# Turning the row maxima with a plain matmul, a full-height low-rank matmul in the first block, and another order of loads in the opening

## The edit

The maxima of a step are turned by a matmul with the maxima as weights and the identity as data, into 32-bit PSUM, where they were turned by a transpose into 16-bit PSUM. l1b and bzl grow to 128 rows, zeroed by GpSimd, and the first block's low-rank matmul reads all of them; the other blocks' read rows 0 to 16. The semaphore clears are dealt out to five engines. Raw weights get four buffers; their loads begin when the third quarter of the first x tile has landed, and the second x tile's load when the fourth has. VectorE takes tile 0's statistics before the first four splits, evicts tile 0's turns after them, and takes tile 1's statistics before the other four. ScalarE runs one square root ahead of the first tile. The load of abf waits for five splits, not eight.

```diff
@@ -175,7 +175,7 @@
         xnT = sb("xnT", [128, KT, TOKC], BF16, XB)
 
         ffw0 = sb("ffw0", [128, 2, 4, 2048], U8, TB)
-        rawl = sb("rawl", [128, 2, 1024], I32, TB + 16384)
+        rawl = sb("rawl", [128, 4, 1024], I32, TB + 16384)
         abf = sb("abf", [128, KT, 17], BF16, TB + 16384)
         tl = sb("tl", [128, 2, 512], F32, TB + 18432)
         xrl = sb("xrl", [128, 4, 512], F32, TB + 24576)
@@ -183,7 +183,7 @@
         xt1 = sb("xt1", [128, 4096], F32, TB + 49152)
         xns = sb("xns", [128, 4096], BF16, TB + 65536)
         scl = sb("scl", [128, 512], F16, TB + 73728)
-        bzl = sb("bzl", [17, 512], BF16, TB + 74752)
+        bzl = sb("bzl", [128, 512], BF16, TB + 74752)
 
         ring = sb("ring", [128, 48, 512], BF16, TB)
         wraw = sb("wraw", [128, 2, 2048], F32, TB + 49152)
@@ -210,7 +210,7 @@
         sc = sb("sc", [128, 2, 512], F16, TB + 63488)
         xr = sb("xr", [128, 3, 512], F32, TB + 65536)
         fy = sb("fy", [128, 2, 512], F32, TB + 71680)
-        l1b = sb("l1b", [17, TOKC], BF16, TB + 75776)
+        l1b = sb("l1b", [128, TOKC], BF16, TB + 75776)
         mx = sb("mx", [128, 2, 128], BF16, TB + 79872)
 
         ident = sb("ident", [128, 128], BF16, TB + 80384)
@@ -220,7 +220,7 @@
         lsc = sb("lsc", [17, 1], F32, TB + 80960)
         stats = sb("stats", [128, 8, 6], F32, TB + 80992)
         mv = sb("mv", [128, 2], F32, TB + 81184)
-        lnc = sb("lnc", [128, 4], F32, TB + 81216)
+        lnc = sb("lnc", [128, 5], F32, TB + 81216)
         rstd, std, epsc = lnc[:, 0:2], lnc[:, 2:3], lnc[:, 3:4]
         ogl = sb("ogl", [128, 2, 128], BF16, TB + 81248)
 
@@ -267,9 +267,10 @@
         s_wst = [sem("wst0"), sem("wst1")]
         s_abf = sem("abf")
         s_ones = sem("ones")
+        s_lz = sem("lz")
         s_l1 = sem("l1")
         s_l1e = sem("l1e")
-        s_rl = [sem("rl0"), sem("rl1")]
+        s_rl = [sem(f"rl{i}") for i in range(4)]
         s_raw = [sem("raw0"), sem("raw1")]
         s_dq = sem("dq")
         s_fr = sem("fr")
@@ -305,8 +306,8 @@
         s_fs = [sem("fs0"), sem("fs1")]
 
         nc.all_engine_barrier()
-        for s_ in sems:
-            nc.sync.sem_clear(s_)
+        for i, s_ in enumerate(sems):
+            [nc.sync, nc.scalar, nc.vector, nc.tensor, nc.gpsimd][i % 5].sem_clear(s_)
         nc.all_engine_barrier()
 
         def oct_free(e, o):
@@ -377,6 +378,9 @@
                 e.dma_start(out=out_rows(u), in_=xrl[:, u % 4, :]).then_inc(s_yl[u % 4], 16)
 
             for m in range(MT):
+                if m == 1:
+
+                    e.wait_ge(s_x[0][3], 16)
                 if m >= 2:
                     e.wait_ge(s_xn, 2 * (m - 1))
                     e.wait_ge(s_cp, m - 1)
@@ -685,7 +689,7 @@
                 e.wait_ge(s_t1, u + 1)
                 if m == 0:
                     e.wait_ge(s_bz[nb % 2], 32 * ((nb - 1) // 2 + 1))
-                e.matmul(pd[u % 3][:, :], l1b[:, m * 128:(m + 1) * 128], bz[:, nb % 2, :],
+                e.matmul(pd[u % 3][:, :], l1b[0:17, m * 128:(m + 1) * 128], bz[:, nb % 2, :],
                          start=True, stop=True, skip_group_check=True).then_inc(s_l2, 1)
 
             def scores(H):
@@ -703,10 +707,12 @@
                 ins.then_inc(s_A, 1)
 
             def turn_max(H):
+
+
                 hh = H % 2
                 e.wait_ge(s_mx, H + 1)
-                e.transpose(ps[:, hh * 1024:hh * 1024 + 64].bitcast(BF16), mx[:, hh, :],
-                            ident).then_inc(s_mt, 1)
+                e.matmul(ps[:, hh * 1024:hh * 1024 + 128], mx[:, hh, :], ident,
+                         start=True, stop=True, skip_group_check=True).then_inc(s_mt, 1)
 
             def scores_t(H):
                 g, hh = divmod(H, 2)
@@ -814,8 +820,8 @@
 
             def split_0(n):
 
-                e.wait_ge(s_rl[n % 2], 16 * (n // 2 + 1))
-                src = rawl[:, n % 2, :].bitcast(U8)[:, 0:4096:4]
+                e.wait_ge(s_rl[n % 4], 16 * (n // 4 + 1))
+                src = rawl[:, n % 4, :].bitcast(U8)[:, 0:4096:4]
                 e.tensor_scalar(ffw0[:, n // 4, n % 4, 0:1024], src, 4, None,
                                 ALU.logical_shift_right)
                 e.tensor_scalar(ffw0[:, n // 4, n % 4, 1024:2048], src, 15, None,
@@ -844,8 +850,9 @@
             def lora_evict(m):
                 if m == 0:
                     e.wait_ge(s_cst, 64)
+                    e.wait_ge(s_lz, 2)
                 e.wait_ge(s_l1, m + 1)
-                e.tensor_scalar(l1b[:, m * 128:(m + 1) * 128], ps[0:17, 1536:1664], lsc[:, 0:1],
+                e.tensor_scalar(l1b[0:17, m * 128:(m + 1) * 128], ps[0:17, 1536:1664], lsc[:, 0:1],
                                 None, ALU.mult).then_inc(s_l1e, 1)
 
             def scale_0(u):
@@ -865,13 +872,15 @@
                 e.tensor_tensor(tl[:, u % 2, :], ps[:, b * 512:(b + 1) * 512], tl[:, u % 2, :],
                                 ALU.add).then_inc(s_t2, 1)
 
+            tile_stats(0)
             for n in range(4):
                 split_0(n)
-            tile_stats(0)
+            tile_evict(0)
+            tile_stats(1)
             for n in range(4, 8):
                 split_0(n)
-            for m in range(MT + 2):
-                if 1 <= m <= MT:
+            for m in range(1, MT + 2):
+                if 2 <= m <= MT:
                     tile_evict(m - 1)
                 if m >= 2:
                     scale_0(m - 2)
@@ -936,7 +945,7 @@
                 e.wait_ge(s_mt, H + 1)
                 if H >= 2:
                     e.wait_ge(s_B, H - 1)
-                mt = ps[p0:p0 + 64, hh * 1024:hh * 1024 + 64].bitcast(BF16)
+                mt = ps[p0:p0 + 64, hh * 1024:hh * 1024 + 128]
                 e.tensor_copy(mts[p0:p0 + 64, :], mt).then_inc(s_r, 1)
 
             def scale(u):
@@ -999,10 +1008,11 @@
             e.dma_start(out=mask, in_=maskin).then_inc(s_cst, 16)
             e.dma_start(out=bvs, in_=bvin).then_inc(s_cst, 16)
             e.dma_start(out=lsc, in_=lscin).then_inc(s_cst, 16)
+
+            e.wait_ge(s_eps, 1)
+            e.activation(lnc[:, 4:5], epsc, AF.Sqrt)
             for m in range(MT):
                 e.wait_ge(s_st, 3 * m + 2)
-                if m == 0:
-                    e.wait_ge(s_eps, 1)
                 e.activation(std, mv[:, 1:2], AF.Sqrt, bias=epsc,
                              scale=1.0 / (XS * XS)).then_inc(s_sq, 1)
                 e.wait_ge(s_rs, m + 1)
@@ -1065,15 +1075,26 @@
 
         def pool_prog(e):
             e.memset(epsc, EPS / (XS * XS)).then_inc(s_eps, 1)
+            e.memset(l1b, 0.0).then_inc(s_lz, 1)
+            e.memset(bzl, 0.0).then_inc(s_lz, 1)
+
+            def raw_load_0(n):
+                if n >= 4:
+                    e.wait_ge(s_dq, n - 3)
+                e.dma_start(out=rawl[:, n % 4, :],
+                            in_=qt[n * 128:(n + 1) * 128, :]).then_inc(s_rl[n % 4], 16)
+
+
+            e.wait_ge(s_x[0][2], 16)
             for n in range(8):
-                if n >= 2:
-                    e.wait_ge(s_dq, n - 1)
-                e.dma_start(out=rawl[:, n % 2, :],
-                            in_=qt[n * 128:(n + 1) * 128, :]).then_inc(s_rl[n % 2], 16)
+                raw_load_0(n)
+            e.wait_ge(s_lz, 2)
             e.dma_start(out=bzl[0:16, :], in_=lorabt[:, 0:512]).then_inc(s_bzl, 16)
             e.dma_start(out=bzl[16:17, :], in_=zrin[:, 0:512]).then_inc(s_bzl, 16)
+            e.wait_ge(s_dq, 5)
+            e.dma_start(out=abf.rearrange("p k r -> p (k r)"), in_=aaug).then_inc(s_abf, 16)
+
             e.wait_ge(s_dq, 8)
-            e.dma_start(out=abf.rearrange("p k r -> p (k r)"), in_=aaug).then_inc(s_abf, 16)
 
             def octet(o):
                 a = (o + 4) % 6
```

## The computation

```python
# x (1, 16384, 4096); EMB 4096, 32 query heads and 8 key/value heads of D = 128
xn = (x - mean(x)) / sqrt(var(x) + 1e-5)
q = einsum('bse,edh->bsdh', xn, Wq) + bq
k = repeat(einsum('bse,edh->bsdh', xn, Wk) + bk, 4, axis=-1)
v = repeat(einsum('bse,edh->bsdh', xn, Wv) + bv, 4, axis=-1)
scores = einsum('bsdh,bseh->bsde', q, k) / sqrt(D)     # 128 x 128 for each token
attn = softmax(scores, axis=-1)
out = einsum('bsde,bseh->bsdh', attn, v).reshape(x.shape)
W = stack([qweight >> 4, qweight & 15], -1).reshape(4096, 4096) * scales[:, None] + zeros[:, None]
ffn = einsum('bsi,oi->bso', xn, W) + 2.0 * (xn @ lora_A.T) @ lora_B.T
result = x + out + ffn
```

## Where the time went without the edit

| what | value |
|---|---|
| time, median of 3 runs | 2062.49 us (2061.92 to 2077.55) |
| profiled execution, time | 2072.12 us |
| profiled execution, span of the slowest core | 2070.6 us (others from 2044.0) |
| TensorE busy | 1924.0 us, 93% |
| VectorE, ScalarE, GpSimd busy | 967.5, 454.7, 613.0 us |
| chain that ended last, by engine | PE 82%, DMA 10%, DVE 4% |

### Its profile

How to read it: one execution, slowest core, us unless ns; L and a number is a source line. 1 busy time by engine, 2 the same in 40 slices (tenths; PEclk the granted TensorE clock), 3 DMA queues, 4 the chain that set the end, 5 groups by cost and what they waited for, 6 DMA issues and landing times.

```text
span 2070.6 us, 38852 instructions; the slowest of 8 cores (2044.0 to 2070.6 us)
## 1 busy us (share of the span) xinstructions
PE 1924.0 (93%) x13696; PEld 887.1 (43%) x13696; DVE 967.5 (47%) x1366; ACT 454.7 (22%) x498; POOL 613.0 (30%) x583
## 2 busy tenths in 40 slices
PE   0899969999897999999999999999999999999996
PEld 0565424344343444444444444444444443444442
DVE  3677322132342102221466567666666665656541
ACT  1556100000010110000233333333333332323320
POOL 1111100000000000000343445554654564565654
PEclk9899978889998999999999999999999999999998
DMA  5666873947889333421344355545555555455444
GB/s 168 214 212 207 173 209 118 197 128 167 232 272 267 113 102 118 144 78 56 103 130 143 116 149 161 151 131 176 161 152 161 158 151 173 137 164 176 147 145 153
DMA packets 192237, 326.66 MB, mean 158 GB/s; under 512 B 75954, under 2 KB 103986, under 8 KB 180658
## 3 DMA queue, kind: packets, MB, share of 16 engines
q1 hardware_dynamic: 146400, 280.84, 44.1%
q0 software_dynamic: 5264, 29.64, 7.2%
q10 hardware_dynamic: 40386, 13.69, 2.8%
HBM read 253.33 MB, written 87.82 MB: 165 GB/s over the span
## 4 chain that ended last, share of the span: by engine, by line
PE 82%; DMA 10%; DVE 4%; issue 1%; POOL 1%; ACT 1%; SPq 0%; POOLq 0%; ACTq 0%; DVEq 0%
PE pd L674 34%; PE ps L616 21%; PE ps L638 8%; PE ps L596 5%; PE ps L699 4%; PE pa L744 3%; DMA vd<-stg 2%; PE ps L724 2%; DMA kd<-stg 2%; PE ps L583 2%; DMA out<-fy 1%; DMA rawl<-qt 1%; DMA wraw<-wq 1%; PE pd L533 1%; DVE mx L930 1%
## 5 line engine op out<-in xcount | busy, mean ns | idle before, releaser
L674 PE MATMUL pd<-ffw,xnT 128*128 128x512 fp8e4 x3584 | 845.6, 383 | 0.4 <-DVE tt L955 0.4
L616 PE MATMUL ps<-ring,xnT 128*128 128x512 bf16 x2048 | 474.4, 398 | 21.0 <-DVE stg L798 20.0
L674 PEld LDWEIGHTS pd<-ffw,xnT 128*128 128x128 bf16 x3584 | 319.6, 98 | 362.8 <-issue 13.4
L930 DVE TENSOR_REDUCE mx<-ps 128x8 bf16<-128x1024 f32 x256 | 312.9, 1222 | 216.6 <-PE ps L699 215.2
L1040 ACT ACTIVATE et<-ps 128x1024 bf16<-128x1024 f32 x256 | 262.1, 1024 | 683.4 <-PE ps L724 683.4
L616 PEld LDWEIGHTS ps<-ring,xnT 128*128 128x128 bf16 x2048 | 207.5, 101 | 287.4 <-issue 120.2
L638 PE MATMUL ps<-xnT,ring 128*128 128x512 bf16 x1024 | 225.7, 383 | 26.7 <-ACT stg L1027 15.5
L798 DVE TENSOR_TENSOR stg<-ps,bias 128x512 bf16<-128x512 f32 x64 | 44.0, 691 | 379.2 <-PE ps L616 339.6
L1152 POOL TENSOR_TENSOR qbd<-qst,mask 128x512 bf16<-128x512 bf16 x128 | 134.6, 1052 | 276.1 <-PE ps L724 275.7
L1152 POOL TENSOR_TENSOR kbd<-kst,mask 128x512 bf16<-128x512 bf16 x128 | 140.5, 1097 | 113.9 <-PE ps L699 106.5
L1160 POOL TENSOR_TENSOR xr<-xr,tt 128x512 f32<-128x512 f32 x112 | 145.0, 1295 | 86.6 <-DVE tt L955 85.9
(11 more groups left out here) (64 smaller groups left out, 1226.6 us busy)
## 6 DMA issues: line engine op xcount, KB each, us to landing
wraw<-wq SPq DMA_DIRECT2D x64, 1024.0 KB, 7.2
xt<-xin SPq DMA_DIRECT2D x64, 512.0 KB, 6.3
raw<-qt SPq DMA_DIRECT2D x56, 512.0 KB, 4.8
xr<-xin SPq DMA_DIRECT2D x112, 256.0 KB, 3.5
out<-xr SPq DMA_DIRECT2D x112, 256.0 KB, 2.7
fy<-out SPq DMA_DIRECT2D x75, 256.0 KB, 3.7
out<-fy SPq DMA_DIRECT2D x75, 256.0 KB, 3.7
od<-avs ACTq DMA_DIRECT2D x512, 18.0 KB
```

The lines of the kernel that those rows point to most:

```text
L616: ins = e.matmul(ps[:, mm * 512:(mm + 1) * 512], xnT[:, k, m * 128:(m + 1) * 128], ring[:, (oo + 4) % 6 * 8 + kk, :], start=(k == 0), stop ...
L674: ins = e.matmul(pd[u % 3][:, :], xnT[:, k, m * 128:(m + 1) * 128], ffw[:, hb % 3, c % 4, q * 512:(q + 1) * 512].bitcast(FP8), start=(c == ...
L930: e.reduce_max(dst, ps[:, hh * 1024:(hh + 1) * 1024].rearrange("p (j i e) -> p j i e", j=2, i=4), axis=AX.X).then_inc(s_mx, 1)
```

## Timing with the edit

Faster: a run takes 0.53% less time than it did.

The changed kernel takes 2054.14 us (median of 12 runs), the kernel before 2063.86 us in the same comparison: 9.7 us less, with a ratio of 0.9947 and a 95% interval from 0.9927 to 0.9967.

What follows compares the result with a forecast made beforehand. The prediction took TensorE, 93% busy with 82% of the chain of waits, to bound nearly the whole run except the opening. Terms of 4, 8, 2 and 1 us summed to 15 us less: 2047 us, range 2033 to 2060.

Steps and rivals of the forecast that it cites:

- the clears of the semaphores: Start of the kernel: clears hold every engine until 7.66 us; split over five queues, an estimated 4 us less.
- the order of the opening: Opening: tile 0's statistics end some 20 us earlier, but tile 2 still comes late; 8 us by the second tile.
- the low-rank matmul: First block: it holds its chain 0.32 us, sixteen times 5 us in all; without a row-count change perhaps 2 us go.
- the turned maxima: Attention steps: turns cost 0.06 us to the next product, 256 times 15 us; a plain matmul counted as 1 us.
- way to a slower end: Opening: tile 1's x and raw tiles share queues, tile 2 is delayed further, plain turn stalls products a little; 2068 us.
- Later stages only shift.: Stages behind the opening: claimed to move in time only, with no term of their own in the 15 us sum.

## Afterwards

### Why the time was right and the largest term was not

The change was forecast to take 15 us off, to 2047 us: 4 from the clears of the semaphores, 8 from the order of the opening, 2 from the low-rank matmul, 1 from the turned maxima. It took off 9.7 and gave 2054.14 us, inside the range of 2033 to 2060. The cause is the opening and the first block: when TensorE starts the first product for k, right behind the first block, the changed kernel is 9.13 us ahead in the mean of the cores (228.53 against 237.66 us, and 237.65 in a second trace of the kernel before). Its parts, each run alone or taken out alone, add up to that: 3.09 us from the spread clears, 2.97 us from the order of loads and statistics, 3.03 us from the low-rank matmul over 128 rows, together 9.09. The forecast's terms miss by 0.9, 5.0 and 1 us too much and 1.0 us too little; a range 27 us wide had room for that.

The clears. The forecast gave 4 us. GpSimd's first work, behind the barrier that follows the clears, moved from 7.66 to 3.98 us with the clears alone spread, and 3.09 of these 3.7 us were still there at the first k product.

The order of the opening. This is the step that was mis-sized: the forecast gave 8 us at the second tile and took it to the end; alone the order gave 3.6 us at the second tile's first product and 2.97 at the first k product. The argument was right: it said that the copy which frees tile 0's buffer still follows the eighth split, so that tile 2 comes late and TensorE waits at its turn. Its first half came out as well: tile 0's statistics were to end some 20 us earlier and ended 17 us earlier with the order alone (20.38 against 37.62 us on the slowest cores). It then charged too little for tile 2. With the order alone the first product came 10.3 us earlier, and 6.6 of these were gone one tile later. In the changed kernel's slowest core the copy ran at 47.11 us, tile 2's last statistics at 60.19 and its scaling from 63.07, against products of tile 0 that ended at 62.54 us. What shows that this is where the gain went: with three quarters of tile 2 loaded before that copy, and nothing else altered, tile 1 followed tile 0 after 13.2 us instead of 17.6, and the first k product came 5.00 us earlier than in the changed kernel. The wait cost twice: on all eight cores of the changed kernel TensorE waited 2.2 to 6.0 us at tile 2's turn, and its granted clock then fell to half for some microseconds (0.81 to 0.91 in the mean from 57 to 75 us). With the earlier load seven cores had neither, a clock of 1.00 in that stretch and no such wait over 1 us.

The forecast's way to a slower end had transfers shared by tile 1 and the raw weights delaying tile 2 further. For tile 2 the earlier load speaks against a limit in the transfers: tile 0's first product stayed at 48.6 us with it (48.8 without), and between 34 and 47 us, when most of that load then ran, the DMA engines of core 7 had been busy 0.41 of the time (0.90 with it). What held tile 2 was the place of its load. The sharing itself is there: from 20 to 34 us, while tile 1 and the raw weights arrived, the DMA share on core 7 of the changed kernel was 0.98 at 292 GB/s, and VectorE waited 11.0 us in all for four raw tiles before it reached tile 1's statistics. What another order of loads would win in that stretch was not tried.

The low-rank matmul. The forecast gave 2 us for a matmul that no longer changes the row count; it is 3.03, and the rows of the traces account for it. Over 17 rows it holds the chain for 0.32 us and the sixteen products behind it for 3.56; over 128 rows it holds it for 0.22 and they take 3.45. That is 0.21 us for each of the fifteen tiles whose low-rank matmul stands among products, or 3.2 us. With only the row count put back, 0.32 and 3.56 came back and the first k product was 3.03 us later. The Trainium skill, page "TensorEngine Tiling (Array Packing)", Key Properties, says that changing the tiling mode drains TensorE. This case's traces agree as far as they go: a 17-row matmul among 128-row products cost 0.21 us more than one over 128 rows. That these 0.21 us are such a drain they do not show. Multiplying by rows of zeros added nothing: over 128 rows the matmul held the chain for 0.22 us, as long as one of the products (3.45 us for sixteen).

The turned maxima. The forecast gave 1 us; nothing of it shows. From a turn's start to the next product's start are 56.5 ns in the mean of all 2048 turns, with transposes as with plain matmuls: the 0.06 us that the forecast hoped to shorten did not change. With the transposes put back into the changed kernel the attention stage took 1005.4 us instead of 1005.1, and the ratio to the kernel before was 0.9946 instead of 0.9947, each with an interval of some 0.4%. The granted clock was 0.99 with either form between 968 and 2038 us on core 7, where one turn stands among thirteen products of a step.

"Later stages only shift." Nearly so. Behind the first k product the changed kernel took 1809.1 us, and the two traces of the kernel before 1817.2 and 1810.6, so the 8 us that the first pair of traces shows there are mostly scatter: in the first trace of the kernel before two cores were granted 0.81 of the clock for 162 us, and the other six took 1812.0. About 2 us in the k products appear in the traces with the new order and not in those without it; why, and why the order alone was timed at 9 us less when it won 3 us by the first k product, stays open.

### What to carry to other kernels

When work is moved forward, follow the buffer that it frees: here the first product came 10 us earlier, and 6.6 us were lost again one tile later, because the copy that let the next tile be loaded had kept its place behind the splits. A short matmul over few rows between full-height ones can cost more than a full-height one (0.21 us more here), and zero rows can be the cheaper filling. When the cores scatter by more than the gain, compare a mark inside the kernel, averaged over the cores, and trace the old kernel twice: one of its two traces here had two cores at a lower clock for 162 us.

### What the runs showed of the hardware that was not expected

Behind the wait for tile 2 TensorE ran at a lower clock, and not for the same time on every core. On core 5 of the changed kernel TensorE was granted its full clock up to 60 us, waited 2.92 us within that stretch, and was then granted 0.51, about 1.2 GHz, from 60 to 65 us; the 32 low-rank matmuls of the tile took 3.58 us. On core 7, after 3.01 us of wait, the clock was 0.66 from 65 to 70 us but up again when these matmuls began, and they took 1.96 us. Stretches of core 5 (from and to, length, TensorE busy with its instructions, granted clock, DMA share, GB/s):

```profile
55.00:60.00 5.00, 2.08 (x18) 1.00 0.90 261
60.00:65.00 5.00, 4.23 (x42) 0.51 0.52 156
65.00:70.00 5.00, 5.00 (x34) 0.81 0.76 295
70.00:75.00 5.00, 5.00 (x37) 1.00 0.24 64
```

On all eight cores of the changed kernel the mean clock from 57 to 75 us was 0.81 or 0.91; with three quarters of tile 2 loaded earlier it was 1.00 on seven, and 0.81 on core 5, the one that still waited (1.76 us). Core 7 in the changed kernel, then with the earlier load:

```profile
57.00:75.00 18.00, 14.53 (x108) 0.91 0.72 218
```

```profile
57.00:75.00 18.00, 17.74 (x165) 1.00 0.53 176
```

VectorE's copy of a turned tile of 64 x 128 became slower when TensorE wrote it in 32 bits. The group's lines in the changed kernel and in the one with transposes (busy time, mean ns of one | idle time before):

```profile
L949 DVE CAST mts<-ps 64x128 bf16<-64x128 f32 x256 | 73.7, 288 | 133.0 <-PE ps L714 131.4
```

```profile
L949 DVE COPY mts<-ps 64x128 bf16<-64x128 bf16 x256 | 56.6, 221 | 134.3 <-PE ps L714 133.4
```

That is 67 ns for each of 256 copies; the attention stage, 1005.1 against 1005.4 us, does not show it. The Trainium skill, page "VectorE: DVE Perf Modes", section "Why PSUM operands drop a tier", says that 32-bit data in PSUM are read at the plain rate and 16-bit data at up to twice it; 288 against 221 ns agrees in direction.

With the new order the cores split into two groups of four. At the first low-rank product they stand at 45.2 to 47.7 and at 50.9 to 52.0 us, where the kernel before had them between 61.5 and 64.2. Which cores lead changed from run to run: cores 1, 2, 5 and 6 in the changed kernel, 0, 3, 4 and 7 with the order alone. But in all five traces with the new order it is exactly one core of each pair (0 and 1, 2 and 3, 4 and 5, 6 and 7). The cause was not tried.
